# Score products of the second attention: the queries' low parts on 64 rows, with a second copy of half of the keys

## What was changed

The products with the queries' high parts stay as they were, over 128 rows. Those with the queries' low parts take 64 rows each: for the first 512 keys the rows on which `AK` has the head's high parts, for the last 512 the other 64 rows, with the high parts of those keys from a new tile `AK2`. SyncE copies them there (`keys_twice`), twice for each pair of heads, and counts the copies on a semaphore that the first attention used. The products of low parts with low parts are no longer computed.

```diff
+    AK2 = arena("AK2", [P, 2, HALF], F32R, 80)
...
+    k_twice = A["stored"]
...
+        def keys_twice(hp):
+            wait(B["k_hi"], 4 * hp + 4)
+            for h in range(2):
+                r, other = slice(h * DH, (h + 1) * DH), slice((1 - h) * DH, (2 - h) * DH)
+                sp.dma_start(f(AK2[other, hp % 2, :]), f(AK[r, hp % 2, h, HALF:N])).then_inc(k_twice, 16)
...
         queries_twice(0, 0)
+        keys_twice(0)
         queries_twice(0, 1)
...
+            keys_twice(hp + 1)
             queries_twice(hp + 1, 0)
             queries_twice(hp + 1, 1)
...
             q = slice(t * P, (t + 1) * P)
-            for lhs in (AQH, AQL):
-                for n in range(2):
-                    got = pe.matmul(PS[:, 2 * (i % 2) + n, :], lhs[:, h, q], AK[:, hp % 2, h, n * HALF:(n + 1) * HALF],
-                                    start=lhs is AQH, stop=lhs is AQL)
+            for n in range(2):
+                pe.matmul(PS[:, 2 * (i % 2) + n, :], AQH[:, h, q], AK[:, hp % 2, h, n * HALF:(n + 1) * HALF], start=True, stop=False)
+            if m == 0:
+                pe.wait_ge(k_twice, 16 * NT + 32 * hp + 32)
+            r, other = slice(h * DH, (h + 1) * DH), slice((1 - h) * DH, (2 - h) * DH)
+            pe.matmul(PS[:, 2 * (i % 2), :], AQL[r, h, q], AK[r, hp % 2, h, 0:HALF], start=False, stop=True)
+            got = pe.matmul(PS[:, 2 * (i % 2) + 1, :], AQL[other, h, q], AK2[other, hp % 2, :], start=False, stop=True)
             got.then_inc(B["s_ps"], 1)
```

## The computation

```python
q = (x @ Wq + bq).reshape(B, S, NH, dh)      # S = 1024, NH = 8, dh = 64
k = (x @ Wk + bk).reshape(B, S, NH, dh)
v = (x @ Wv + bv).reshape(B, S, NH, dh)
scores = jnp.einsum('bqhd,bkhd->bhqk', q, k) / jnp.sqrt(jnp.float32(dh)).astype(x.dtype)
attn = jax.nn.softmax(scores, axis=-1)
ctx = jnp.einsum('bhqk,bkhd->bqhd', attn, v).reshape(B, S, D)
sa = ctx @ Wo + bo
x = _layernorm(x + sa, g1, beta1)
```

## Baseline

| | us |
|---|---|
| median of 3 runs (lowest, highest) | 983.98 (983.9, 984.09) |
| the profiled execution's own time | 987.7 |
| its span | 984.8 |
| TensorE busy in the span | 827.7 (84%) |
| VectorE busy | 734.8 (75%) |
| ScalarE busy | 491.2 (50%) |
| GpSimd busy | 359.8 (37%) |
| score products (line 2123), first and last start | 561.6, 829.7 |

### Profiler output for the unedited kernel

One profiled execution on the slowest core, in us unless ns is written; L12 is line 12 of the kernel. 1 busy time (PEld: TensorE's weight loads), 2 busy tenths in 40 slices (PEclk: granted clock), 3 DMA queues, 4 the chain that ended last, 5 costly groups with the idle time before them and its releaser, 6 DMA issues.

```text
span 984.8 us, 13432 instructions
## 1 busy us (share of the span) xinstructions
PE 827.7 (84%) x4363; PEld 649.7 (66%) x4363; DVE 734.8 (75%) x1475; ACT 491.2 (50%) x891; POOL 359.8 (37%) x242
## 2 busy tenths in 40 slices
PE   2998999889756998599999889999999988556980
PEld 2776786367545887488888767677777766335760
DVE  7898988987996554993317677877877787897648
ACT  3266876545463554223131565666666565553440
POOL 2000000000304453014333375886876767504430
PEclk9999999989967999799999999999999999867995
DMA  5120000073153445442111400100100320463334
GB/s 166 33 35 1 1 2 0 2 262 102 59 223 93 137 148 212 172 139 76 54 44 64 123 17 22 44 22 22 33 1 22 111 83 1 178 239 95 120 128 161
DMA packets 56018, 84.78 MB, mean 86 GB/s; under 512 B 9056, under 2 KB 31840, under 8 KB 55568
## 3 DMA queue, kind: packets, MB, share of 16 engines
q1 hardware_dynamic: 49872, 64.01, 20.0%
q0 software_dynamic: 6080, 19.93, 6.2%
HBM read 57.18 MB, written 22.54 MB: 81 GB/s over the span
## 4 chain that ended last, share of the span: by engine, by line
PE 57%; DVE 32%; issue 5%; ACT 3%; DMA 3%; SPq 0%; POOL 0%; DVEq 0%; POOLq 0%; ACTq 0%
PE PS L340 38%; PE PS L2134 4%; PE PS L2149 3%; DVE neg_max L1686 3%; DVE APL L1054 3%; PE PS L2148 3%; PE PS L2123 2%; DVE late_columns L1250 2%; PE PS L1805 2%; DVE stats L1062 1%; PE PS L1972 1%; DVE W2L L1054 1%; DVE early_columns L1250 1%; DMA YT<-expert_rows 1%; DVE XN L1760 1%
## 5 line engine op out<-in xcount | busy, mean ns | idle before, releaser
L671 POOL TENSOR_SCALAR AP__209<-AP__209,rden 128x1024 f32<-128x1024 f32 x64 | 182.1, 2849 | 73.9 <-DVE rden L1691 72.4
L1054 DVE TENSOR_TENSOR APL<-PS,APH 128x512 fp32r<-128x512 f32 x128 | 83.1, 680 | 41.0 <-ACT APH L703 40.8
L703 ACT ACTIVATE APH<-PS 128x512 fp32r<-128x512 f32 x128 | 72.2, 599 | 63.7 <-PE PS L2134 39.2
L639 POOL MEMSET b<- 72x1024 f32 x1 | 1.0, 953 | 235.5 <-DVE neg_max L1268 235.5
L1686 DVE TENSOR_REDUCE neg_max<-PS 128x1 f32<-128x1024 f32 x64 | 78.0, 1219 | 9.5 <-PE PS L2123 9.0
L340 PE MATMUL PS<-XTH,WH 128*128 128x512 f32 x224 | 80.7, 407 | 4.9 <-DVE XTL L1054 3.8
L2134 PE MATMUL PS<-ident,AP__209 128*128 128x128 f32 x512 | 70.7, 279 | 12.7 <-DVE APL L1054 11.1
L2134 PEld LDWEIGHTS PS<-ident,AP__209 128*128 128x128 f32 x512 | 58.4, 142 | 29.8 <-issue 16.1
L340 PE MATMUL PS<-XTL,WH 128*128 128x512 f32 x224 | 77.8, 394 | 0.0
L340 PE MATMUL PS<-XTH,WL 128*128 128x512 f32 x224 | 77.6, 393 | 0.0
L992 ACT ACTIVATE AP__209<-PS,neg_max 128x1024 f32<-128x1024 f32 x64 | 71.5, 1117 | 9.3 <-DVE neg_max L1686 8.8
(11 more groups left out here) (328 smaller groups left out, 2305.0 us busy)
## 6 DMA issues: line engine op xcount, KB each, us to landing
YT<-expert_rows SPq DMA_DIRECT2D x12, 512.0 KB, 7.5
counts<-CT SPq DMA_DIRECT2D x8, 512.0 KB, 4.8
W1R<-in_L_ffn_w SPq DMA_DIRECT2D x8, 512.0 KB, 4.7
W2R<-in_L_ffn_w SPq DMA_DIRECT2D x8, 512.0 KB, 5.3
normalised<-XN SPq DMA_DIRECT2D x2, 2048.0 KB, 7.5
CG<-counts SPq DMA_DIRECT2D x8, 512.0 KB, 3.9
RAW<-in_L_gnn_W SPq DMA_DIRECT2D x16, 256.0 KB, 2.8
W1R<-in_L_ffn_W SPq DMA_DIRECT2D x8, 512.0 KB, 6.8
```

Source lines behind the costliest of these rows:

```text
L671: gp.tensor_scalar(AP_[:, i % 4, :], AP_[:, i % 4, :], rden[:, i % 4:i % 4 + 1], None, ALU.mult).then_inc(B["norm"], 1)
L703: act.activation(dst, src, Copy, **kw).then_inc(s, 1)
L1054: v.tensor_tensor(dst, src, f(hi), ALU.subtract).then_inc(s, 1)
```

## Expected

TensorE was taken to bound the second attention, 562 to about 835 us. One slot saved in each of 64 score steps gives 14.6 us; two thirds, about 10 us, reach the end: 974 us, between 968 and 985.

## On the chip

Change in run time: +0.27%.

| | before | after |
|---|---|---|
| median of 15 runs each, us (lowest, highest) | 984.09 (982.49, 986.99) | 986.91 (984.94, 990.81) |
| ratio, 95% interval | | 1.0027 [1.0015, 1.0039] |
| span of the profiled execution, us | 984.8 | 986.8 |
| TensorE busy, us | 827.7 | 829.9 |
| TensorE loading weights, us | 649.7 | 634.1 |

The kernel is 2.8 us slower, above the range that was given. The second attention is as full of TensorE as before. The first view is the busy table of the changed kernel, as in the earlier trace rows: stretch, its length, busy time of TensorE, its weight loads, VectorE, ScalarE and GpSimd, granted clock, DMA share, GB/s.

The account below looks back on a forecast made before the run.

Parts of the forecast that it names:

- the open step: Score steps of the second attention: the two low-part products, on 64 different rows each, run side by side in the array.
- The sum of 14.6 us less TensorE work: Second attention's 64 score steps: each takes three product slots instead of four, saving 64 x 0.23 = 14.6 us.
- the other case that was priced: Score steps: the low-part products merely follow each other instead of running side by side, leaving the kernel at 984 us.
- The strongest way to the other side: Score steps: array empties between 128 rows and 64, 0.32 us exposed against 0.23 saved, 6 us slower, 990 us; one in seven.
- two thirds of saved TensorE work reach the end: Second attention: about 10 of 14.6 us saved shorten the kernel, as the chain also runs through VectorE, whose work stays.
- the copies of the keys cost nothing: Two transfers per pair of heads, off the chain, several products before the first score; counted as nothing.
- the granted clock would change nothing in this stage: Second attention: granted clock is 0.98 and 1.00 in two stretches of 40 us, so nothing was expected from it.

## Afterwards

### Why the prediction was wrong

The forecast was 974 us, between 968 and 985; the kernel takes 986.91 where the one before takes 984.09, ratio 1.0027 [1.0015, 1.0039]. The main cause: each step of the scores now changes from products on 128 rows to products on 64 and back. At a change the next weights are not loaded behind the product in front: the load starts together with its product and stands in the open. A step's four products took 0.91 us and now take 0.98 until the transposes, although the two low products run side by side in one slot (0.23 us, from one product's start to the next); the two changes cost 0.30 us there, and another 0.06 in the transposes behind them (0.85 instead of 0.79 for eight).

- That two products on different rows run side by side was called the open step, and it held: in the step shown both start at 682.62 us. With both put on the same 64 rows, one ran behind the other: a step took 1.21 us and the kernel 993.65 us, 6.7 more. The Trainium skill, "TensorE: Matmul & The Clock Gate", section "Part 3: Packing small matmuls — row/col tiling", says that such products overlap; the trace agrees, with starts at most 0.01 us apart.
- The sum of 14.6 us less TensorE work, one slot in each of 64 steps, is the first step that failed. It counted the shared slot and put the change of rows at nothing, because products of 128 and 64 columns alternate at 0.23 us each; that figure is of columns and says nothing of rows. In place of 0.23 us less, a step takes 0.07 us more until the transposes. Two further changes in a step, put between the same four products with none side by side in either kernel, made the step 1.60 us instead of 1.21 and the kernel 1003.6 us instead of 993.65. So the other case that was priced, low products that merely follow each other at 984 us, left out the changes too: on the same 64 rows they follow each other, at 993.65.
- The strongest way to the other side, an array that runs empty between 128 rows and 64, was given one chance in seven, and its mechanism is the one that the runs show. Its size was near: 0.32 us exposed per step by the prediction, 0.30 and 0.06 measured. Its 6 us slower came out as 2.8. In the slots alone 64 x 0.07 = 4.5 us, with the transposes up to 8 us, are more TensorE work; not all of it ends in the time, and which wait takes up the rest was not resolved. In the two profiles the stretch from the first score product to the start of the last step grew from 266.6 to 268.4 us. The Trainium skill, "TensorEngine Tiling (Array Packing)", section "Key Properties", states a drain for every change of tiling mode; the trace agrees for 128 and 64 rows, where two further changes of a step cost 0.39 us. Between products of 128 and 64 columns the trace shows no such cost, 0.23 us from product to product as without a change; whether these are run as two modes no row shows.
- That two thirds of saved TensorE work reach the end is the second step that failed. With one of the low products left out and no change of rows, 14.6 us less work brought 3.4 us (983.73 to 980.33), since TensorE's waits grew from 20.6 to 31.2 us, mostly for VectorE's low parts. So three slots a step, free of changes, lead to 980 us, not to 974. The prediction kept a third back for VectorE's part of the chain; with TensorE busy for 38 to 39 us in 40, VectorE's results still came so soon behind that three quarters were lost.
- That the copies of the keys cost nothing held: with the copies and the wait for them, and the products as before, the kernel took 983.73 us, ratio 0.9996 [0.9983, 1.0009].
- That the granted clock would change nothing in this stage held: from 600 to 640 and from 680 to 720 us it is 0.99 and 1.00, where it was 0.98 and 1.00.

### What to carry to other kernels

Two products on half the rows each can share a slot, but price the change of rows into and out of the group (here about 0.2 us each, a product's slot being 0.23) before counting the slots saved. One pair in a step saved 0.23 us and cost 0.36; with the pairs of two steps behind each other, two high products and both pairs took 1.21 us instead of 1.38, though that order brought waits of its own and a kernel of 1028.42 us. Look at when the weight loads start: a load that starts with its product, with idle time "issue" in front, is one in the open. And before turning saved work of a busy engine into time, leave that work out in a run: an engine busy for 96% gave back a quarter here, because it then waited for the next engine's results.

### What the runs showed of the hardware that was not expected

- A change between 128 and 64 rows costs about 0.2 us in either direction: 0.09 us in which nothing starts, as the next product begins 0.07 us before the record in front ends instead of 0.16, and about 0.11 us of the load itself (a record of 0.49 us instead of 0.39); in front of the eight transposes the load cost 0.06. A second pair on 64 rows behind the first has its load hidden and lasts 0.39 us.
- Going between products of 128 and 64 columns costs nothing that the trace shows, 0.23 us from start to start.
- The granted clock dips at other places in each profile: from 828 to 834 us it was 0.78 before and 1.00 after; from 900 to 906 us, in a stage that the change doesn't touch, 1.00 before and 0.64 after. So the spans of two profiles alone (984.8 and 986.8 us) don't give the size of the change, and the steps are compared where the clock was full.
